# A graph network's kernel: the mask phase looped over two groups on TensorE with a second set of one-hots, and 13 of 17 wide products of zeros in the sum phase, each load of offsets directly behind some of them

### Which function is being tuned?

```python
f1 = relu(x[row] @ nb_W[l] + nb_b[l])
f2 = relu(x[col] @ self_W[l] + self_b[l])
h = relu(concatenate([f1, f2], axis=1) @ att1_W[l] + att1_b[l])
log_alpha = (h @ att2_W[l] + att2_b[l])[:, 0]
mask = clip(sigmoid(log_alpha) * (ZETA - GAMMA) + GAMMA, 0.0, 1.0)
rowsum = segment_sum(mask, row, num_segments=n) + 1e-06
d_inv_sqrt = clip(rowsum ** (-0.5), 0.0, 10.0)
vals = mask * d_inv_sqrt[row] * d_inv_sqrt[col]
x = segment_sum(vals[:, None] * x[col], row, num_segments=n)
out = out + x
```

### What was edited?

In phase A TensorE's loop has two groups in its body where it had four. The one-hots to be turned and those for the sums by row are now two sets of two buffers, both built by VectorE: one set for group g + 2 ahead of the mask of group g, the other for group g + 1 behind it. The products with the row side wait for the sums of the group before the last, where they waited for its addition. In phase B the products of zeros in one quad are 13 instead of 17, and each of the two loads of offsets stands directly behind such products, ahead of the sums that use them.

```diff
--- before.py
+++ after.py
@@ -162,7 +162,7 @@
         col_id = sb("col_id", [PARTS, TILES + AHEAD], I32)
         mask = sb("mask", [PARTS, TILES + AHEAD], F32)
         block_of = sb("block_of", [1, TILES + AHEAD], mybir.dt.int16)
-        spot_of = sb("spot_of", [1, TILES + 2 * U], mybir.dt.int16)
+        spot_of = sb("spot_of", [1, TILES], mybir.dt.int16)
 
 
         words = p3.bitcast(I32)
@@ -199,7 +199,8 @@
             return [sb(f"{name}{h}", shape, dt) for h in range(2)]
 
         onehots = sb("onehots", [PARTS, 4 * U, PARTS], BF16)
-        onehot = [onehots[:, h * U:(h + 1) * U, :] for h in range(4)]
+
+        hot_a, hot_b = ([onehots[:, h * U:(h + 1) * U, :] for h in (first, first + 1)] for first in (0, 2))
         onehot_t = ring("onehot_t", [PARTS, U, PARTS], F32)
         look_t = [onehot_t[c % 2][:, :, :].rearrange("p k m -> p (k m)").bitcast(BF16)
                   [:, c // 2 * U * PARTS:(c // 2 + 1) * U * PARTS]
@@ -209,6 +210,7 @@
         small = ring("small", [PARTS, 8, U], F32)
         mask3 = ring("mask3", [PARTS, U, 3], BF16)
         rows_now = ring("rows_now", [PARTS, U], F32)
+        rows_a, rows_b = rows_now, ring("rows_b", [PARTS, U], F32)
 
 
         g_hot = sb("g_hot", [PARTS, U, PARTS], F32)
@@ -265,7 +267,7 @@
         a_hot, a_tr, a_trc, a_p, a_sum, a_sig, a_m3, a_row = (
             sem("a_hot"), sem("a_tr"), sem("a_trc"), sem("a_p"),
             sem("a_sum"), sem("a_sig"), sem("a_m3"), sem("a_row"))
-        a_ch, a_rows = sem("a_ch"), sem("a_rows")
+        a_ch, a_rows, a_hotb = sem("a_ch"), sem("a_rows"), sem("a_hotb")
         m_rows, m_ch, m_sqrt, m_d, m_y, m_yst = (
             sem("m_rows"), sem("m_ch"), sem("m_sqrt"), sem("m_d"), sem("m_y"), sem("m_yst"))
         g_idx, g_got, g_w, g_o, g_acc = two("g_idx"), two("g_got"), sem("g_w"), sem("g_o"), sem("g_acc")
@@ -517,7 +519,7 @@
                     pe.wait_ge(a_hot, l * (GROUPS + 2) + (g + 1))
                     pe.wait_ge(a_trc, l * (GROUPS + 2) + g)
                     for k in range(U):
-                        last = turn(bank_t[:, k, :], onehot[j][:, k, :], ident_b[:, :])
+                        last = turn(bank_t[:, k, :], hot_a[j][:, k, :], ident_b[:, :])
                     last.then_inc(a_tr, 1)
 
                 def row_terms(h, g, *read):
@@ -532,17 +534,18 @@
                     last.then_inc(a_p, 1)
 
                 turn_hot(0, 0)
-                row_terms(0, 0, a_add[2], l * QUADS)
+                row_terms(0, 0, a_sum, l * GROUPS)
                 turn_hot(1, 1)
-                with pe.Fori(0, QUADS) as b:
-                    for j in range(4):
-                        g = b * 4 + j
-                        row_terms((j + 1) % 2, g + 1, a_add[(j + 3) % 4], l * QUADS + (b + (j > 0)))
-                        turn_hot((j + 2) % 4, g + 2)
-                        at = [pe.snap(r, min_val=0, max_val=BLOCKS - 1) for r in blk[j % 2]]
+                with pe.Fori(0, GROUPS // 2) as b:
+                    for j in range(2):
+                        g = b * 2 + j
+                        row_terms(1 - j, g + 1, a_sum, l * GROUPS + g)
+                        turn_hot(j, g + 2)
+                        at = [pe.snap(r, min_val=0, max_val=BLOCKS - 1) for r in blk[j]]
+                        pe.wait_ge(a_hotb, l * (GROUPS + 1) + (g + 1))
                         pe.wait_ge(a_m3, l * GROUPS + (g + 1))
                         for k in range(U):
-                            last = plus(bank_r[:, ds(at[k] * 4, 3)], onehot[j][:, k, :], mask3[j % 2][:, k, :])
+                            last = plus(bank_r[:, ds(at[k] * 4, 3)], hot_b[j][:, k, :], mask3[j][:, k, :])
                         last.then_inc(a_row, 1)
                 plus(bank_r[:, 0:4], zeros_b[:, 0:PARTS], zeros_b[:, 0:4]).then_inc(m_rows, 1)
 
@@ -585,26 +588,24 @@
                 for j in range(2):
                     pick_rows(0, j)
                 clear(bank[2]).then_inc(k_o[2], 1)
-                spots(0, 0)
                 with pe.Fori(0, QUADS) as b:
                     m = l * QUADS + b
                     for i in range(3):
                         k = b * 3 + i
                         pe.wait_ge(*joined(l, b, i - 3))
                         clear(bank[i])
-                        stay_busy(2)
+                        if i == 0:
+                            stay_busy(2)
+                            spots(0, b * 4 * U)
                         pe.wait_ge(k_w, l * (K_STEPS + 1) + k + 1)
                         pe.wait_ge(k_xin[i], (l * QUADS + (b + 1)) * 16)
                         sum_edges(bank[i], i, k_hot[i], k_x[i]).then_inc(k_o[i], 1)
-                        if i == 0:
-                            spots(1, (b * 4 + 2) * U)
-                        if i == 2:
-                            spots(0, (b * 4 + 4) * U)
                         pick_rows(b, i + 2)
                         if i == 1:
                             pe.wait_ge(g_acc, m)
                             clear(bank[3])
                             stay_busy(1)
+                            spots(1, (b * 4 + 2) * U)
                             pe.wait_ge(g_w, m + 1)
                             pe.wait_ge(g_xs, (m + 1) * 2)
                             sum_edges(bank[3], 3, g_hot, g_x).then_inc(g_o, 1)
@@ -850,7 +851,6 @@
             by_step = block_of[0:1, 0:TILES].rearrange("p (t k) -> p t k", k=U)
             spots = spot_of[0:1, 0:TILES].rearrange("p (t k) -> p t k", k=U)
             link(v.tensor_tensor(spots, by_step, by_step[:, :, 0:1].to_broadcast(steps_wide), ALU.subtract))
-            v.memset(spot_of[0:1, TILES:TILES + 2 * U], 0)
             v.tensor_scalar(spot_of[0:1, 0:TILES], spot_of[0:1, 0:TILES], float(HID), None, ALU.mult).then_inc(s_edges, 1)
             dve.wait_ge(s_edges, 1)
             dve.wait_ge(t_table, 16)
@@ -875,18 +875,18 @@
                         dve.wait_ge(n_qst[h], n * 16)
                         v.tensor_copy(q_step[h][:, :, :], both[:, :, HID:2 * HID]).then_inc(n_q[h], 1)
 
-                def build_hot(j, g, used):
-
-                    v.tensor_copy(rows_now[j % 2][:, :], row_lo[:, ds(g * U, U)]).then_inc(a_rows, 1)
-                    dve.wait_ge(a_row, l * (GROUPS + 1) + used)
-                    dve.wait_ge(a_rows, l * (GROUPS + 2) + (g + 1))
+                def build_hot(to, rows, g, n, free, signal):
+
+                    v.tensor_copy(rows[:, :], row_lo[:, ds(g * U, U)]).then_inc(a_rows, 1)
+                    dve.wait_ge(*free)
+                    dve.wait_ge(a_rows, l * (2 * GROUPS + 3) + (n + 1))
                     for k in range(U):
-                        last = v.tensor_scalar(onehot[j][:, k, :], iota_b[:, :], rows_now[j % 2][:, k:k + 1], None,
-                                               ALU.is_equal)
-                    last.then_inc(a_hot, 1)
-
-                build_hot(0, 0, 0)
-                build_hot(1, 1, 0)
+                        last = v.tensor_scalar(to[:, k, :], iota_b[:, :], rows[:, k:k + 1], None, ALU.is_equal)
+                    last.then_inc(signal, 1)
+
+                for g in range(2):
+                    build_hot(hot_a[g], rows_a[g], g, g, (a_tr, l * (GROUPS + 2)), a_hot)
+                build_hot(hot_b[0], rows_b[0], 0, 2, (a_row, l * (GROUPS + 1)), a_hotb)
                 v.memset(acc[:, :, :], 0.0).then_inc(l_end, 1)
                 with dve.Fori(0, QUADS) as b:
                     for j in range(4):
@@ -895,7 +895,7 @@
                         at = g * U
                         e = Steps(a_ch, (l * GROUPS + g) * 9)
                         sm, m3 = small[h], mask3[h]
-                        build_hot((j + 2) % 4, g + 2, g)
+                        build_hot(hot_a[h], rows_a[h], g + 2, g * 2 + 3, (a_tr, l * (GROUPS + 2) + (g + 1)), a_hot)
                         dve.wait_ge(a_p, l * (GROUPS + 1) + (g + 1))
                         dve.wait_ge(a_got[j], (l * QUADS + (b + 1)) * GOT)
                         v.tensor_tensor(hidden[h][:, :, :], bank_p[h], got[j][:, :, 0:HID], ALU.add).then_inc(a_add[j], 1)
@@ -917,6 +917,8 @@
                         link(v.tensor_tensor(sm[:, 4, :], sm[:, 3, :], m3[:, :, 0], ALU.subtract), e)
                         link(v.tensor_copy(m3[:, :, 1], sm[:, 4, :]), e)
                         v.tensor_tensor(m3[:, :, 2], sm[:, 4, :], m3[:, :, 1], ALU.subtract).then_inc(a_m3, 1)
+                        build_hot(hot_b[1 - h], rows_b[1 - h], g + 1, g * 2 + 4,
+                                  (a_row, l * (GROUPS + 1) + (g + 1)), a_hotb)
 
                 e = Steps(m_ch, l * 7)
                 dve.wait_ge(m_rows, l + 1)
```

### What did one profiled run look like?

The page is one execution under the profiler, slowest core; times in us unless marked ns, Lnnn a source line. Parts: engine busy times, 40 slices in busy tenths (PEclk is TensorE's granted clock), DMA queues, the critical chain, the costliest instruction groups (busy, mean ns, idle before and its releaser), DMA issues.

```text
span 12688.7 us, 191342 instructions
## 1 busy us (share of the span) xinstructions
PE 6420.6 (51%) x45495; PEld 5605.2 (44%) x45814; DVE 6938.3 (55%) x27777; ACT 2029.3 (16%) x4175; POOL 6048.7 (48%) x6324
## 2 busy tenths in 40 slices
PE   2144444444477764444444467775444444447776
PEld 1143333333466653333333356664333333336665
DVE  8844444444577754444444467775444444447777
ACT  0021111111122231111111122222111011112222
POOL 0056666666433326666666633333666666653332
PEclk6555555555678775555555578776555555557777
DMA  0022222222422232222222332232222222242222
GB/s 16 13 57 57 58 57 57 58 57 57 71 76 77 77 70 58 57 57 57 58 57 57 56 78 77 76 76 64 58 57 57 58 57 57 58 65 77 76 77 69
DMA packets 921874, 778.06 MB, mean 61 GB/s; under 512 B 697300, under 2 KB 700660, under 8 KB 921460
## 3 DMA queue, kind: packets, MB, share of 16 engines
q0 software_dynamic: 199680, 368.45, 13.9%
q1 hardware_dynamic: 722164, 409.31, 11.9%
HBM read 620.19 MB, written 157.08 MB: 61 GB/s over the span
## 4 chain that ended last, share of the span: by engine, by line
another core or an unknown queue 31%; DVE 29%; PE 21%; issue 15%; DMA 1%; ACT 1%; DVEq 1%; POOL 0%; ACTq 0%; SPq 0%; POOLq 0%
PE bank L457 8%; DVE onehots L884 6%; PE bank L566 5%; PE bank L561 5%; DVE hidden L903 3%; DVE small L906 3%; DVE hidden L901 3%; DVE acc L791 2%; DVE acc L792 2%; DVE mask L916 1%; DVE mask L918 1%; DVE small L911 1%; DVE p_all L953 1%; DVE small L913 1%
## 5 line engine op out<-in xcount | busy, mean ns | idle before, releaser
L530 PE MATMUL bank<-p_all,onehot_t 128*128 x10032 | 2301.8, 424 | 2756.4 <-ACT onehot_t L643 1859.6
L530 PEld LDWEIGHTS bank<-p_all,onehot_t 128*128 128x128 f32 x10032 | 2187.1, 330 | 2835.8 <-issue 2835.8
L431 POOL DMA_INDIRECT got<-qx_table,index x2496 | 2429.1, 973 | 1559.0 <-ACT index L658 804.6
L444 POOL DMA_INDIRECT got<-y_table,index x1248 | 1202.2, 963 | 2553.7 <-ACT index L699 2085.2
L884 DVE TENSOR_SCALAR onehots<-iota_b,rows_now 128x128 bf16<-128x128 bf16 x5040 | 885.2, 277 | 2160.0 <-remote 2087.0
L431 POOL DMA_INDIRECT k_hot<-qx_table,index x1248 | 1183.0, 948 | 1122.3 <-ACT index L658 789.1
L643 ACT CAST onehot_t<-bank 128x1024 f32<-128x1024 bf16 x630 | 637.8, 1012 | 5982.3 <-remote 5602.8
L953 DVE SCALAR_TENSOR_TENSOR p_all<-iota_b,col_hi,bank 128x104 f32<-128x104 bf16 x3768 | 965.3, 319 | 1029.4 <-remote 696.7
L457 PE MATMUL bank<-mask,onehots 128*128 128x3 bf16 x4992 | 504.6, 175 | 1882.8 <-issue 1862.5
L431 POOL DMA_INDIRECT g_hot<-qx_table,index x1248 | 1183.4, 948 | 387.2 <-issue 381.8
L457 PEld LDWEIGHTS bank<-mask,onehots 128*128 128x128 bf16 x4992 | 409.1, 113 | 1985.5 <-issue 1961.2
(11 more groups left out here) (156 smaller groups left out, 9139.9 us busy)
## 6 DMA issues: line engine op xcount, KB each, us to landing
p_all<-col_rows SPq DMA_DIRECT2D x474, 256.0 KB
kept_x<-got SPq DMA_DIRECT2D x312, 256.0 KB
k_x<-kept_x SPq DMA_DIRECT2D x312, 256.0 KB
got<-qx_table,index POOLq DMA_INDIRECT x2496
kept_x<-g_hot SPq DMA_DIRECT2D x156, 256.0 KB
p_all<-kept_x SPq DMA_DIRECT2D x156, 256.0 KB
g_hot<-qx_table,index POOLq DMA_INDIRECT x1248
k_hot<-qx_table,index POOLq DMA_INDIRECT x1248
```

What stands on the lines that cost most here:

```text
L431: pool.indirect_dma_start(got[j][:, k, :], None, qx_table, bass.IndirectOffsetOnAxis(ap=index[j][:, k:k + 1], axis=0)).then_inc(a_got[j], 16)
L444: pool.indirect_dma_start(got[j][:, k, 0:HID], None, y_table, bass.IndirectOffsetOnAxis(ap=index[j][:, k:k + 1], axis=0)).then_inc(g_got[j ...
L530: last = mm(bank_p[h][:, k, :], onehot_t[h][:, k, :], p_all[:, ds(ids[k], 1), :].rearrange("p o d -> p (o d)"), start=True, stop=True)
```

### What were the times without the change?

| | |
|---|---|
| time, median of three executions | 12704.64 us (12689.73 to 12710.95) |
| time of the profiled execution | 12690.49 us |
| span of the profiled execution | 12688.7 us |
| TensorE products (PE) busy | 6420.6 us, 51% |
| TensorE weight loads (PEld) busy | 5605.2 us, 44% |
| VectorE (DVE) busy | 6938.3 us, 55% |
| GpSimd (POOL) busy | 6048.7 us, 48% |
| ScalarE (ACT) busy | 2029.3 us, 16% |
| chain that ended last, largest shares | 31% another core or an unknown queue, DVE 29%, PE 21%, issue 15% |
| granted TensorE clock, mean | 0.6 |

### What was predicted before the run?

The prediction took TensorE's instruction stream to bound phase A, with code fetched again for a too long body. From 12705 us it took 1340 us for phase A and 100 us for phase B: 11265 us, given as 11270, range 11000 to 12600 us.

### Faster or slower?

Slower: a run takes 4.8% more time than it did.

The change made the kernel slower: 13310.39 us (13297.53 to 13320.37) against 12703.98 us (12688.27 to 12718.8), a ratio of 1.0477 with a 95% interval of 1.0465 to 1.0488. That is 606 us more.

What follows compares the result with a forecast made beforehand.

Steps and rivals of the forecast that it cites:

- The case that it gave for slower: Phase A: gaps stay as the shorter body is refetched, added one-hots (885 us) join the chain; some 13300 us, chance 0.21.
- a part of the 1.89 us that a load leaves empty: Phase B: empty TensorE time at a load of offsets, partly coverable by wide products; within the 100 us counted.
- 100 us for phase B in all: Phase B: gain counted from four fewer products (at most 323 us) and covered load gaps, mostly taken back by VectorE.
- The fear that fewer fillers lower the clock: Phase B: fewer products of zeros may lower TensorE's granted clock; no separate size given.
- the sign of the moved loads: Phase B: moving the loads was to gain, as wide products cover part of 1.89 us; within the 100 us.
- The step that carried the prediction, 1340 us: Phase A: halving TensorE's body ends refetch gaps; GpSimd's 1594 us of waits, less 250 us, give 1340 us won.
- a gap labelled "issue": Phase A: 2.63 us between TensorE's sums by row with nothing to wait for, read as code fetched again.
- standing behind TensorE: Phase A: VectorE and GpSimd held up by TensorE; one-hots wait 2087 us, GpSimd 1594 us for its next index.
- The added one-hots: Phase A: second set adds 885 us to VectorE, 1.4 us a group, hidden under some 10 us of gathers, costing nothing.

### Why was the prediction wrong?

It forecast 11270 us, in a range of 11000 to 12600 us, and 13310 us were measured. The case that it gave for slower named about this time (13300 us), but by a mechanism that did not bring it; that the number is near is chance.

**The main cause of the measured time** is the place of the two loads of offsets in phase B. With the loads moved alone, and all 17 products of zeros kept, the kernel took 13169 us against 12667 us, a ratio of 1.040. The whole of the new phase B, in the kernel before, had 1.038, and the whole change 1.048.

**How the loads cost that.** The prediction said that the wide products of zeros could cover a part of the 1.89 us that a load leaves empty. The opposite came: with the loads moved, each left 3.2 us empty (3.19 and 3.18 us in one quad) behind the products of zeros ahead of it (five in 1.24 us, two in 0.59 us). Behind the gap came the dearest products that the phase has, the sums in fp32, and they found the clock at half speed: 3.48 and 3.65 us for 16 of them where 1.89 us is their time at 2.4 GHz. The gaps themselves were not new. In the kernel before, both loads stood behind fp32 sums and ahead of cheap look-ups. One left 1.89 us empty, the only gap that the prediction had read, and the 24 look-ups behind it took 1.27 to 1.77 us; behind the other the look-ups came in pieces with 2.89 us empty between them, and the clock was at half speed there too (0.50 over 2.6 us). Over the whole kernel the empty time ahead of TensorE's products of phase B grew by only 85 us with the loads moved (1034 to 1119 us), but nearly all of it went from the look-ups (908 to 75 us) to the fp32 sums (77 to 1044 us), and these were busy 1793 us (567.1 + 541.1 + 386.6 + 298.6) instead of 1342 us, 451 us more. So the cost is mostly the half clock on the fp32 sums, not more empty time. That the gap lowers the clock is read from their order in the timeline; no run changed the clock alone.

The Trainium skill, TensorE: Matmul & The Clock Gate, section "What's actually happening", has two states, 1.2 GHz idle and 2.4 GHz busy, set by how busy the array has been. By that rule products behind a stretch in which the array stood still can be slow, and the trace agrees: 0.52 of full speed over the 5.6 us behind a gap of 3.19 us, 1.00 over 6.3 us without one. The Trainium skill, Runtime: NRT & Kernel Launch, section "Instruction fetch mechanics", puts a register load at about 200 ns for each register; by it the 16 offsets of one load are an estimated 3.2 us, and the measured gap of 3.18 to 3.19 us agrees, if the load starts only when the products ahead of it are done.

**The products of zeros.** I counted 100 us for phase B in all. The four products fewer, alone, gave 48 us (ratio 0.9962, 0.9949 to 0.9975): the sign was right. The fear that fewer fillers lower the clock was right in kind and small in size: 0.76 instead of 0.80. The step that failed here is the sign of the moved loads: a gain was forecast, and they cost 502 us.

**The gain in phase A.** The step that carried the prediction, 1340 us, was that the gaps between TensorE's sums by row were code fetched again because the body of four groups was too long, and that they would go with a body of two. It failed, and nothing was won. With the body halved a quad took 50.43 us against 50.26 us. With the old phase B, the new phase A took 1.006 of before with two groups in the body and 1.009 with four. The page of the kernel before counts 30 packets of instructions (24 + 6) in the whole execution, far fewer than one for each of the 156 quads. With half of the gathers left out and TensorE's code untouched, the idle time ahead of the sums by row fell from 1883 us to 13.5 us: the gaps come with the gathers. What in a gather brings them stays open, and so does what they cost: the kernel fell from 12717 to 9641 us, but the 2496 gathers left out had taken about as much, 3120 us, of GpSimd alone. I had read a gap labelled "issue" as a matter of the engine's own code. The trace of before already spoke against it: in the stretch from 3002.8 to 3013.9 us VectorE (13.60 us idle) and ScalarE (16.04 us idle) stood still too. I had put VectorE and GpSimd down as standing behind TensorE, without asking whether what they wait for was not long done: ScalarE's input was ready at 3002.78 us, and it began at 3014.37 us; VectorE's was ready at 3000.51 us, and it began at 3014.11 us. The Trainium skill, Runtime: NRT & Kernel Launch, section "Instruction fetch mechanics", gives TensorE a far larger store for instructions than the other engines, 2048 against 512; that agrees with a length of body that cost next to nothing here.

**The added one-hots.** The prediction priced them at 885 us of VectorE and hid them. Measured were 893 us of work, and with the new phase A alone 76 us in the time, 0.6%. That they stay hidden was nearly right, but for another reason: VectorE's empty time ahead of its one-hots became some 670 us shorter (2160 to 1493 us), so they fell for the most part into the slow stretches that the prediction had expected to go.

**The case for slower** let the gaps stay and put the one-hots into the chain. The gaps did stay, though not for the reason given; the one-hots in the chain, which were to bring the time, cost 76 us and not 600.

### What carries over to other kernels?

Put a load of registers where cheap work that doesn't need it follows, and behind long work, not directly ahead of the dearest products that use it; fillers of 0.6 to 1.2 us did not shorten a gap of 3.2 us. Price a gap in TensorE by what comes behind it: here the slower products cost 451 us where the empty time grew by 85 us. Before a gap called "issue" is read as an engine's own code, look at the other engines in the same microseconds: if all of them are slow together, the cause is likely shared, and one run with half of the suspected traffic left out shows whether the gaps go with it. Such a run also takes away the work itself, so its time is not the price of the gaps.

### What did the runs show of the hardware?

- A load of 16 registers, directly ahead of products at the loaded offsets, left 3.17 to 3.19 us empty four times in two quads when the 17 products of zeros stood there. In the kernel after, with 13, one load of a quad left 3.18 us and the other 1.50 to 1.75 us, in two quads; what shortened it was not tried. Behind 16 fp32 products at full clock, and ahead of products that don't use the registers, a load left 1.89 us.
- Software gathers (0.97 us each, one every 1.25 us) came with slow stretches of about 10 us in phase A, in which VectorE's steps of 0.17 us stood 1.2 to 1.6 us apart and ScalarE nearly stood still. Three such stretches of the kernel before ended 3.2 to 3.4 us after GpSimd had run out of indices and stopped. With every second gather left out the stretches were gone, and a quad took some 31 us (1620 us for 52 of them) instead of 50. That is 19 us less, about what the 16 gathers had taken of GpSimd's own time (16 times 1.25 us = 20 us); its waits for an index stayed (1708 us in all, 1599 us before).
